# Output stores of the last stage moved from SyncE's queue to ScalarE's, two steps behind

## The diff under test

The stores leave SyncE's program and go into ScalarE's, behind the Silu of the step: in step q ScalarE issues the two stores of step q - 2, once VectorE has done that step's sum, and behind the last step those of the last two. SyncE issues nothing but loads; before each it still waits until the stores of the buffer's earlier step have landed. The closing wait for all stores moves to ScalarE. Buffers, sizes and the work of the other engines stay.

```diff
--- before.py
+++ after.py
@@ -1409,7 +1409,6 @@
         @block.sync
         def _(sp):
             x1r = d["x1"].rearrange("q b k n -> q (b k) n")
-            out = by_step(d["out"].rearrange("b t d -> (b t) d"))
             shares = d["shares"][SLOTS:SLOTS + 2 * B * S, :].rearrange("(k q p c) d -> q p k (c d)", k=2, q=STEPS, p=P)
 
             def fetch(q, turn):
@@ -1417,17 +1416,8 @@
                 sp.dma_start(xr[turn][:].rearrange("p t d -> p (t d)"), x1r[q]).then_inc(got_loaded[turn], 16)
                 sp.dma_start(got[turn][:].rearrange("p k t d -> p k (t d)"), shares[q]).then_inc(got_loaded[turn], 16)
 
-            for q in range(RING):
-                fetch(q, q)
             for q in range(STEPS):
-                turn = q % RING
-                sp.wait_ge(mix_added, q + 1)
-                for c in range(TPS):
-                    sp.dma_start(out[q, c], xr[turn][:, c, :]).then_inc(out_sent[turn], 16)
-                if q + RING < STEPS:
-                    fetch(q + RING, turn)
-            for sent in out_sent:
-                sp.wait_ge(sent, 32 * (STEPS // RING))
+                fetch(q, q % RING)
 
         @block.gpsimd
         def _(pool):
@@ -1483,11 +1473,24 @@
                 reach(act, gated, q - 1)
                 a.activation(zs[par][:].rearrange("p a c n -> p (a c n)"), bank_z[par][:], ACT.Silu).then_inc(z_ready, 1)
 
+            out = by_step(d["out"].rearrange("b t d -> (b t) d"))
+
+            def send(q, turn):
+                act.wait_ge(mix_added, q + 1)
+                for c in range(TPS):
+                    act.dma_start(out[q, c], xr[turn][:, c, :]).then_inc(out_sent[turn], 16)
+
             stage(0, 0)
             for q in range(STEPS):
                 if q + 1 < STEPS:
                     stage(q + 1, (q + 1) % 2)
                 silu(q, q % 2)
+                if q > 1:
+                    send(q - 2, (q - 2) % RING)
+            for q in range(STEPS - 2, STEPS):
+                send(q, q % RING)
+            for sent in out_sent:
+                act.wait_ge(sent, 32 * (STEPS // RING))
 
         @block.vector
         def _(dve):
```

## The computation

```python
x = L0_attn_x
xn = _layernorm(x)
x = x + _L0_attn_ref(xn, ...) + _L0_ffn_ref(xn, ...)
xn = _layernorm(x)
x = x + _L1_attn_ref(xn, ...) + _L1_ffn_ref(xn, ...)
# end of _L1_attn_ref: y is the convolution's output, z the gate half of the input projection
#     y = y * silu(z);  return einsum('bhl,dh->bld', y, W_out)
# end of _L1_ffn_ref: each token adds the weighted results of its 2 experts
```

## Baseline

| quantity | value |
|---|---|
| median of 3 runs | 1659.63 us (1656.95 to 1660.06) |
| profiled execution, own time | 1658.52 us |
| its span, first to last instruction | 1656.5 us |
| granted TensorE clock, mean | 0.974 of full speed |
| busy share of the span: PE, PEld, DVE, ACT, POOL | 89%, 78%, 61%, 38%, 28% |
| first and last gate activation of the last stage (start) | 1541.5 and 1636.2 us |

### One profiled run, no edit

One profiled execution on the slowest core, in us unless ns is written; L12 is line 12 of the kernel. 1 busy time (PEld: TensorE's weight loads), 2 busy tenths in 40 slices (PEclk: granted clock), 3 DMA queues, 4 the chain that ended last, 5 costly groups with the idle time before them and its releaser, 6 DMA issues. The chain is left out here.

```text
span 1656.5 us, 39869 instructions
## 1 busy us (share of the span) xinstructions
PE 1469.6 (89%) x12452; PEld 1286.1 (78%) x12453; DVE 1008.1 (61%) x2288; ACT 634.8 (38%) x1413; POOL 469.0 (28%) x708
## 2 busy tenths in 40 slices
PE   0699999999999999999995998665999999999864
PEld 0588888888888888888884887553899989999753
DVE  5578778788788787787863696221444444444532
ACT  1334444444344344444432222111444444444641
POOL 2122112122122121221211376750333333333211
PEclk9999999999999999999997999997999999999997
DMA  8123233333332332333324246998111111111444
GB/s 252 47 72 94 71 87 85 79 86 78 87 89 71 88 92 73 85 83 80 89 77 156 83 122 203 361 359 243 49 46 48 48 48 46 47 48 40 150 128 134
DMA packets 180978, 175.11 MB, mean 106 GB/s; under 512 B 25687, under 2 KB 155482, under 8 KB 180698
## 3 DMA queue, kind: packets, MB, share of 16 engines
q1 hardware_dynamic: 165690, 147.00, 31.2%
q0 software_dynamic: 8448, 17.58, 3.0%
q10 hardware_dynamic: 6800, 10.03, 1.9%
HBM read 84.45 MB, written 48.12 MB: 80 GB/s over the span
## 5 line engine op out<-in xcount | busy, mean ns | idle before, releaser
L737 DVE TENSOR_TENSOR probs<-bank_s,decay 128x768 f32<-128x768 f32 x256 | 233.0, 951 | 5.3 <-PE bank_s L509 4.6
L509 PE MATMUL bank_s<-q_roped,k_roped 64*128 64x256 f32 (+1 forms) x2048 | 203.5, 338 | 14.5 <-DVE q_roped L751 14.5
L1359 POOL DMA_INDIRECT scratch_shares<-slot_result,slot_home x136 | 130.2, 958 | 296.7 <-DVE slot_home L1335 291.7
L509 PEld LDWEIGHTS bank_s<-q_roped,k_roped 64*128 64x128 f32 x2048 | 168.1, 188 | 45.8 <-issue 21.4
L521 PE MATMUL bank_av<-probs,v_rows 128*64 128x256 f32 (+1 forms) x2048 | 194.7, 332 | 0.2 <-ACT attn_outT L632 0.2
L632 ACT ACTIVATE attn_outT<-bank_av 128x512 f32<-128x512 f32 x128 | 76.6, 598 | 251.2 <-PE bank_av L521 251.2
L521 PEld LDWEIGHTS bank_av<-probs,v_rows 128*64 128x64 f32 x2048 | 127.0, 137 | 52.5 <-issue 0.4
L1338 DVE TENSOR_TENSOR slot_rowsT_low<-bank_rowsT,slot_rowsT_high 128x128 fp32r<-128x128 f32 x136 | 39.6, 292 | 208.7 <-ACT slot_rowsT_high L1314 208.7
L1310 ACT ACTIVATE silu_a<-bank_a 128x448 f32<-128x448 f32 x136 | 73.9, 543 | 221.2 <-PE bank_g L1267 221.2
L628 ACT ACTIVATE head_rows<-bank_q 128x512 f32<-128x512 f32 x160 | 95.6, 598 | 161.1 <-PE bank_q L488 139.0
L943 POOL DMA_INDIRECT scratch_slot_in<-h_rows,slot_of_choice x128 | 128.0, 1000 | 87.0 <-DVE slot_of_choice L1091 48.3
(11 more groups left out here) (267 smaller groups left out, 3288.6 us busy)
## 6 DMA issues: line engine op xcount, KB each, us to landing
head_turned<-head_rows SPq DMA_DIRECT2D x640, 64.0 KB, 2.0
toeplitz<-scratch_kpad SPq DMA_DIRECT2D x24, 1024.0 KB, 11.1
scratch_slot_in<-zero_rows SPq DMA_DIRECT2D x34, 264.0 KB, 2.9
slot_rows<-scratch_slot_in SPq DMA_DIRECT2D x136, 66.0 KB, 1.8
taps_then_toeplitz<-scratch_kpad SPq DMA_DIRECT2D x8, 1024.0 KB, 11.3
expert_shares<-scratch_shares SPq DMA_DIRECT2D x32, 256.0 KB, 2.9
x<-in_x SPq DMA_DIRECT2D x8, 512.0 KB, 7.2
scratch_x2T<-x2T SPq DMA_DIRECT2D x32, 128.0 KB, 1.8
```

Of the source, the lines that this page charges most:

```text
L509: last = t.matmul(bank_s[j][:, h, c * S:c * S + S - c * P], kf[par][r, u // 2, c * P:(c + 1) * P], qs[u][r, j, c * P:S], start=True, stop= ...
L737: v.tensor_tensor(pp[u % 2][:, j], bank_s[j][:, :, 0:SCW], decay[:, 2 * u + j], ALU.mult).then_inc(mask_ready, 1)
L1359: g.indirect_dma_start(d["shares"], bass.IndirectOffsetOnAxis(ap=home[at][:, 0:1], axis=0), orow[ring][:], None).then_inc(stored[ring], 16)
```

## On the chip

Run time went down by 2.2%.

| | before | after |
|---|---|---|
| median | 1658.77 us (4 runs, 1656.95 to 1660.06) | 1623.2 us (4 runs, 1618.0 to 1623.86) |
| profiled execution, own time and span | 1658.52 and 1656.5 us | 1623.25 and 1621.3 us |
| granted TensorE clock, mean | 0.974 | 0.982 |

The ratio is 0.9776, 95% interval 0.9758 to 0.9794: faster by 2.2%.

A forecast was written before the change was run, and what follows sets the result against it. Bound: SyncE's queue waiting for store landings. From the third gate activation at 1546.63, 29 steps of 2.45 end at 1617.7; 0.6 + 3.7 issue and 2.3 landing give 1624.3; plus 3.1, about 1628 us, range 1616 to 1645.

The forecast's parts named there:

- The bound: Last stage: SyncE's queue sets the pace, each turn of store issue, landing wait and next load taking 3.74 us.
- The step: Last stage after the change: 2.45 us a step, between overlap of store issues with activations (2.2 to 2.4) and none (2.95).
- the forecast sum: Whole kernel: span end at 1624.3 us plus 3.1 us between span and median, giving about 1628 us.
- the time outside the span: Whole kernel: 3.1 us between the profiled span and the median of the runs, added to the forecast span.
- The end behind the last gate activation: Last three steps' stores after the 29 steps: about 0.6 + 3.7 us of issue and 2.3 us of landing.
- The claim on the sums: Last stage: VectorE's sums are due over a microsecond before the lagged stores on ScalarE ask for them.
- The way to the other side: ScalarE waits each step for store issue and earlier sums, 3.6 us or more, about 1661 us; given little, slower 0.03.

## Looking back

### Why the prediction was right, and where its terms were off

**The main cause.** In the kernel before, SyncE's queue issued the stores of a step and directly behind them the load that had to wait until those stores had landed. The queue stood still for that landing in each of 24 turns, 46.9 us in all, 1.95 us each; every later load came that much later, and VectorE's sums waited 46.3 us for data. In the changed kernel the loads no longer come late for VectorE, and the time fell from 1658.77 to 1623.2 us (ratio 0.9776, interval 0.9758 to 0.9794). That this wait is the cause, and not the second queue, is shown by a kernel that left all transfers on SyncE's queue and only put each load two steps further back: it took 1625.35 us against 1660.08, the wait for stores fell to 0.8 us and the step to 2.20 us. The time of the stores' issue was not the limit either: in that kernel the queue issues as much as before.

The Trainium skill, page Trainium Kernel Development and Optimization, section Key Constraints, says that issuing from several engines saves the sequencer's issue time alone, as all transfers share the same engines. The runs are in line with it, 1623.2 us with two queues and 1625.35 with one, intervals overlapping, but they hardly test it, as the steps of both kernels (2.30 and 2.20 us) were not held up by transfers. The page Perfetto Trace Analysis of the Trainium skill, section DMA Optimizations, says that it may make sense, with loops above all, to give inputs one issuing engine and outputs another. Here that worked, but because of the order of waits, which one queue can have as well.

**The bound, right.** The prediction said that nothing that computes sets the pace, but the queue's turn of store issue, landing and load, 3.74 us in the turn it read (3.96 on average). It took the sums that the stores wait for to be long ready, and they were: from the tenth step on, the stores began 5 to 25 us after their sum. The rest of the stage bears it out: from the third to the last gate activation the 29 steps took 89.55 us before and 66.66 after, and the waits for loads are gone from VectorE.

**The step, near in size, but set in another way.** It was forecast at 2.45 us, between full overlap of ScalarE's store issues with its activations (2.2 to 2.4) and none (2.95). Measured were 2.30. The issues do overlap: one ran from 1574.11 to 1574.74 beside a Silu from 1573.82 to 1574.40. But what set the 2.30 us was not the share of issue time beside activations. ScalarE's queue waited for a sum in every step, and the chain from store issue over copy, Silu and gated product to the sum of the step two further on took 4.58 us, 2.29 a step. With a lag of one step the same chain, 4.48 us in the step read, had to fit into each step; with a lag of four it had room, and the step was TensorE's 2.20 us. That it came out so near to TensorE's pace at a lag of two is luck as far as the prediction goes, which put the wait for sums at nothing.

29 steps of 0.15 us are 4.4 us, about the whole distance from the forecast sum (1624.3 + 3.1 = 1627.4) to the time. The smaller terms cancel: the stage began 1.4 us later than in the profile before, and the time outside the span was 1.9 us and not 3.1, a figure taken between the span of one run and the median of others. The end behind the last gate activation was forecast at 6.6 us and took 6.6, but in other parts: 0.6 for the Silu, 3.7 of store issue and 2.3 of landing in the forecast; 4.75 of issue, begun beside the Silu and with the waits for the last sums in it, and 1.8 of landing behind it in the trace. That both add up to 6.6 is chance.

**The claim on the sums, wrong.** The prediction gave the slower outcome little chance because the sums were to be ready over a microsecond before the lagged stores ask for them. They weren't, in any of the first 29 steps: the stores began 0.03 to 0.04 us after the sum, as at 1573.53 behind a sum that ended at 1573.50 (1573.08 + 0.42). ScalarE's queue asks early, since it runs ahead of the activations: those stores were issued before the Silu that stands ahead of them in the program had begun (1573.82).

**The way to the other side, real but for the lag.** It was that ScalarE waits in each step until earlier sums are done and stores issued, at 3.6 us a step or more. The wait came about in each step, but at a lag of two it cost 0.1 us. With a lag of one step it cost what was feared: 4.55 us a step, 1690.15 us in the one run, 30 us slower than the kernel before, though SyncE's queue held nothing but loads. So the move of the stores pays only together with its lag.

**What now sets the pace.** At a lag of two, the chain through the sums, 0.1 us a step above TensorE's 2.20. A longer lag trades this for a longer drain: at a lag of four the steps gained 2.9 us and the end lost 1.7, and the median of 1621.04 us can't be told from 1623.2 by the intervals. Whether the second queue itself is worth anything is open at this size.

### What to carry to other kernels

Look in each queue for a transfer that waits for another one issued just ahead of it: the whole landing time is then paid in each turn, and neither busy shares nor bandwidth show it, only the gap between the queue's issues and the queue's own list of waits. Moving the wait a few steps further back in the same queue cures it as well as a second queue does. Before a transfer goes onto the queue of an engine that computes, ask what it waits for: a wait that is not long over stops that engine's work in every step, so give it a lag that covers the sum it waits for, and count the stores that the lag leaves for the end. The chain from one such wait to the next, divided by the lag, should stay under the step of the engine that is to set the pace: here some 4.5 us against 2.20, too long at a lag of one, just over at two, and well within at four. By this estimate a lag of three would do; it was not run.

### What the runs showed of the hardware

- A queue of ScalarE runs ahead of its activations: with a lag of two, stores were issued at 1573.53 while the copy ahead of them (1572.82 to 1573.92) still ran and the Silu ahead of them (1573.82) had not begun. An activation behind an issue starts right after the issue ends (issue to 1572.77, copy at 1572.82).
- The issue of one 64 KB store cost ScalarE's queue as much as SyncE's, some 0.6 us. A load issue of 0.33 us took 0.59 when it came straight behind two stores in the same queue (the kernel with all transfers on SyncE's).
- Store landings grew from a median of 2.4 us before to 3.2 after, and those of the share loads from 2.9 to 4.1. The higher rate alone (206 GB/s in place of 144) does not explain it: with all transfers on SyncE's queue the stage moved 205 GB/s, and the landings took 2.5 and 3.1; with two queues and a lag of four they took 2.8 and 3.8 at 209 GB/s. The cause is open. With eight buffers the longer landings cost nothing that a wait of VectorE shows.
